# First cross-attention of a decoder: from a rolled loop over batches to an unrolled stream of tiles, its result kept in SBUF

**Trace summary.** How to read it: one execution, slowest core, us unless ns; L and a number is a source line. 1 busy time by engine, 2 the same in 40 slices (tenths; PEclk the granted TensorE clock), 3 DMA queues, 4 the chain that set the end, 5 groups by cost and what they waited for, 6 DMA issues and landing times. The chain is left out here.

```text
span 1609.2 us, 23346 instructions
## 1 busy us (share of the span) xinstructions
PE 1231.3 (77%) x7412; PEld 710.3 (44%) x7442; DVE 1103.1 (69%) x2072; ACT 872.1 (54%) x1426; POOL 928.5 (58%) x963
## 2 busy tenths in 40 slices
PE   4689889989987398999863677269999999456542
PEld 2234433444432254566562576135555555234421
DVE  1699999989989336888815366456776766258772
ACT  3786687687684023444411466126666666346663
POOL 1688989989878302443415355286666661136664
PEclk9799999999999779999965899679999999755565
DMA  4131231231230300000064300100000000100000
GB/s 130 69 105 41 79 112 47 78 112 47 72 106 7 80 0 15 21 22 28 14 145 179 91 24 26 45 11 11 15 15 15 15 9 8 34 20 19 16 14 20
DMA packets 70442, 77.19 MB, mean 48 GB/s; under 512 B 9376, under 2 KB 59232, under 8 KB 69824
## 3 DMA queue, kind: packets, MB, share of 16 engines
q1 hardware_dynamic: 66880, 69.23, 14.3%
q0 software_dynamic: 2304, 4.79, 0.8%
q10 hardware_dynamic: 1152, 1.85, 0.3%
HBM read 59.71 MB, written 16.14 MB: 47 GB/s over the span
## 5 line engine op out<-in xcount | busy, mean ns | idle before, releaser
L656 POOL TENSOR_TENSOR mb_g<-mb_h,mb_crep 128x1024 f32<-128x1024 f32 x128 | 300.3, 2357 | 61.7 <-DVE mb_h L587 53.0
L587 DVE TENSOR_TENSOR_SCAN mb_h<-mb_dA,mb_dBx 128x1024 f32<-128x1024 f32 x128 | 291.4, 2276 | 9.4 <-issue 8.6
L350 PE MATMUL mb_yps<-mb_g,mb_ident 128*128 128x512 f32 x512 | 252.3, 617 | 28.3 <-POOL mb_g L656 28.2
L580 DVE TENSOR_TENSOR mb_dBx<-mb_du,mb_dBx 128x1024 f32<-128x1024 f32 x128 | 154.8, 1210 | 39.8 <-POOL mb_du L688 32.6
L460 ACT ACTIVATE mb_dA<-mb_dl,mb_a_neg 128x510 f32<-128x510 f32 x256 | 166.4, 710 | 24.1 <-DVE mb_h L587 23.8
L1933 DVE TENSOR_REDUCE sa_mx<-sa_mps 128x3 f32<-128x384 f32 x256 | 130.5, 551 | 54.7 <-PE sa_mps L1743 52.5
L1860 ACT ACTIVATE sa_p<-sa_sps 128x384 f32<-128x384 f32 x256 | 112.2, 493 | 95.5 <-PE sa_sps L1759 93.8
L350 PEld LDWEIGHTS mb_yps<-mb_g,mb_ident 128*128 128x128 f32 x512 | 97.6, 194 | 123.5 <-issue 69.5
L990 POOL TENSOR_TENSOR xa_e<-xa_e,xa_rc 128x1024 f32<-128x1024 f32 x32 | 60.2, 1902 | 113.6 <-DVE xa_rc L965 113.6
L337 PE MATMUL mb_dBx<-mb_bc,mb_sel 128*128 128x512 bf16 x234 | 73.7, 391 | 15.9 <-DVE mb_h L587 14.7
L2589 POOL TENSOR_SCALAR tl_hq<-tl_hr 128x512 bf16<-128x512 f32 x32 | 61.5, 1921 | 18.2 <-ACT tl_hr L2358 16.2
(11 more groups left out here) (369 smaller groups left out, 3024.5 us busy)
## 6 DMA issues: line engine op xcount, KB each, us to landing
mb_crep<-mb_c_rows SPq DMA_DIRECT2D x64, 512.0 KB, 4.0
ff_w<-ff_w_w SPq DMA_DIRECT2D x2, 2048.0 KB, 12.9
x_sorted<-ff_xs SPq DMA_DIRECT2D x1, 2640.0 KB, 17.9
ff_xs<-x_sorted SPq DMA_DIRECT2D x10, 264.0 KB, 5.3
mb_xt<-x SPq DMA_DIRECT2D x8, 256.0 KB, 4.2
x<-mb_xo SPq DMA_DIRECT2D x8, 256.0 KB, 2.3
xa_xt<-x SPq DMA_DIRECT2D x16, 128.0 KB, 2.1
x<-xa_xo SPq DMA_DIRECT2D x16, 128.0 KB, 1.8
```

The lines of the kernel that those rows point to most:

```text
L350: m = pe.matmul(yps[:], ident[:], g[S % R][:, e, :], start=False, stop=(i == Q - 1 and e == 1))
L580: V.tensor_tensor(dBx[S % RP][:], du[j][:].unsqueeze(1).broadcast_to([P, 2, N]), dBx[S % RP][:], ALU.mult).then_inc(dBx_done, 1)
L587: V.tensor_tensor_scan(h[S % R][:].rearrange("p e n -> p (e n)"), dA[S % R][:].rearrange("p e b t -> p (e b t)"), dBx[S % RP][:].rearrange ...
L656: G.tensor_tensor(g[S % R][:], h[S % R][:], crep[:, 2 * i:2 * i + 2, :], ALU.mult).then_inc(g_done, 1)
```

**Old kernel.**

| | before |
|---|---|
| time of the kernel, median of 3 | 1613.86 us |
| the profiled execution: time | 1611.13 us |
| the profiled execution: span | 1609.2 us, 23346 instructions |
| busy over the whole span, PE / DVE / ACT / POOL | 77% / 69% / 54% / 58% |
| first weight load issued for the cross-attention | 547.46 us |
| folds of the weights | 561.1 to about 576 us |
| keys of all batches | 576.0 to about 607 us |
| first and last scores | 610.3 and 797 us |
| one batch on TensorE, from its transposes of x to the next ones | 694.15 to 706.30 us, idle 0.93 to 1.17 us |
| one batch's residual and statistics on VectorE | 694.39 to 695.74 us |
| first transfer issued and first matmul of the switch feed-forward | 817.71 and 825.53 us |

**Reference program.**

```python
def _L0_xattn_ref(query, context, w_q, w_kv, w_out, b_out):   # 16 heads of 64
    q = query @ w_q                                # 16 x 256 x 1024
    k, v = jnp.split(context @ w_kv, 2, axis=-1)   # context: 16 x 64 x 96
    ...
    scores = jnp.einsum('bhqd,bhkd->bhqk', q, k) * 64 ** (-0.5)
    attn = jax.nn.softmax(scores, axis=-1)
    out = jnp.einsum('bhqk,bhkd->bhqd', attn, v)
    return out.transpose(0, 2, 1, 3).reshape(B, NQ, 1024) @ w_out + b_out

x = _layernorm(x + _L0_xattn_ref(x, ctx_768, ...), axis=-1)
x = _layernorm(x + _L0_ffn_ref(x, ...), axis=-1)
```

**Change tried.** The cross-attention's loop is written out over 32 tiles, one tile per step on every engine. The weights are laid out on 128 partitions (two heads side by side) and are waited for in pairs of transfers. The values are computed for two batches by one matmul with 128 context rows; a copy of the context with the two batches of each pair swapped (ctxS) serves the odd heads, and ScalarE takes the result out in two halves of 64 partitions. The keys of batches 8 to 15 are built in the first eight tiles of the stream, two heads per tile, and all keys are taken out of PSUM in strided pieces by ScalarE (in the setup by VectorE as well). The addition of epsilon is now on GpSimd and the normalisation on ScalarE, writing into an SBUF tensor that the switch feed-forward reads. The core of the diff:

```diff
-def xattn0_stage(nc, x_in, x_out, w):
+def xattn0_stage(nc, x_in, x, w):
...
+    U, I = B, NTILE
+    XR, ER, PR, VR = 3, 3, 2, 6
+    HALF = B * S // 2
+    K1 = NH // 2
...
+        wqT = s.sb("wqT", [P, PAIRS, P])
+        wkT = s.sb("wkT", [P, PAIRS, DC])
+        wvT = s.sb("wvT", [P, PAIRS, DC])
+        wo = s.sb("wo", [P, PAIRS, D])
         ctxT = s.sb("ctxT", [DC, B * S])
+        ctxS = s.sb("ctxS", [DC, B * S])
...
+        xt = [s.sb(f"xt{k}", [P, NT, D]) for k in range(XR)]
+        xb = [s.sb(f"xb{k}", [P, NT, D]) for k in range(4)]
+        xT = [s.sb(f"xT{k}", [P, T]) for k in range(2)]
+        vp = [s.sb(f"vp{k}", [P, PAIRS, D]) for k in range(VR)]
+        e = [s.sb(f"e{k}", [P, NH, S]) for k in range(ER)]
+        mx = [s.sb(f"mx{k}", [P, NH]) for k in range(2)]
+        sm = s.sb("sm", [P, NH])
+        rc = [s.sb(f"rc{k}", [P, NH]) for k in range(2)]
+        pT = [s.sb(f"pT{k}", [P, PAIRS, P]) for k in range(PR)]
+        r = [s.sb(f"r{k}", [P, NT, D]) for k in range(2)]
         stats = s.sb("stats", [P, NT, 6])
...
+        def past(eng, sem, n):
+            if n > 0:
+                eng.wait_ge(sem, n)
+        def parts_before(i):
+            return 2 + sum(1 for j in range(min(i, I)) if j % 2 == 0 and j // 4 + 1 < U // 2)
+        def part_at(i):
+            return i % 2 == 0 and i // 4 + 1 < U // 2
...
+            for dst, src in ((wqT, w["wqT"]), (wkT, w["wkT"])):
+                sp.dma_start(dst[:], src).then_inc(q_ld, 16)
+            for dst, src in ((wvT, w["wvT"]), (wo, w["wo"])):
+                sp.dma_start(dst[:], src).then_inc(v_ld, 16)
+            for dst, src in ((ctxT, w["ctxT"]), (ctxS, w["ctxS"])):
+                sp.dma_start(dst[:], src).then_inc(c_ld, 16)
+            for dst, src in ((ident, w["ident"]), (bias, w["bias"])):
+                sp.dma_start(dst[:], src).then_inc(o_ld, 16)
+            for u in range(U):
+                if u >= XR:
+                    sp.wait_ge(xb_done, u - XR + 1)
+                    sp.wait_ge(xT_mm, u - XR + 1)
+                sp.dma_start(xt[u % XR][:], x_in[u]).then_inc(x_ld[u % XR], 16)
+            sp.wait_ge(xo_done, U)
...
+            rows = [slice(DH * n, DH * n + DH) for n in range(2)]
+            pe.wait_ge(q_ld, 32)
+            for g in range(4):
+                for a in range(2):
+                    for n in range(2):
+                        pe.matmul(banks[2 * g + n][0:DC, a * P:(a + 1) * P], wkT[rows[n], 2 * g + a, :],
+                                  wqT[rows[n], 2 * g + a, :], start=True, stop=True)
+            pe.wait_ge(v_ld, 32)
+            for g in range(4):
+                for a in range(2):
+                    for n in range(2):
+                        m = pe.matmul(banks[2 * g + n][0:DC, 2 * P + a * P:2 * P + (a + 1) * P],
+                                      wvT[rows[n], 2 * g + a, :], wo[rows[n], 2 * g + a, :], start=True, stop=True)
+                m.then_inc(m_mm, 1)
+            pe.wait_ge(c_ld, 32)
+            for h in range(NH):
+                if h % 4 == 0:
+                    pe.wait_ge(m_act, h // 4 + 1)
+                    pe.wait_ge(m_dve, h // 4 + 1)
+                if h == 0:
+                    pe.wait_ge(m_act, 3)
+                    pe.wait_ge(m_dve, 3)
+                if h >= KB:
+                    pe.wait_ge(*((k_act, (h - KB) // 2 + 1) if h % 2 == 0 else (k_dve, (h - KB) // 2 + 1)))
+                pe.matmul(banks[h % KB], mT[:, h, :], ctxT[:, 0:HALF], start=True, stop=True).then_inc(k_mm, 1)
+            pe.wait_ge(o_ld, 32)
+            def turn_x(u):
+                pe.wait_ge(x_ld[u % XR], 16 * (u // XR + 1))
+                past(pe, xT_ev, u)
+                past(pe, k1_ev, min(2 * u - 0, K1) if u > 0 else 0)
+                for t in range(NT):
+                    m = pe.transpose(xps[:, t * P:(t + 1) * P], xt[u % XR][:, t, :], ident[:])
+                m.then_inc(xT_mm, 1)
+            def scores(i):
+                u, q = divmod(i, 2)
+                pe.wait_ge(xT_ev, u + 1)
+                past(pe, sub_done, i - 1)
+                if u >= U // 2:
+                    pe.wait_ge(k1_ev, NH)
+                for c in range(2):
+                    m = pe.matmul(sps[q][:, c, :], xT[u % 2][:, q * P:(q + 1) * P], kall[:, u, 8 * c:8 * c + 8, :],
                                   start=True, stop=True)
+                m.then_inc(s_mm, 1)
+            def later_keys(h, turned):
+                pe.wait_ge(xT_ev, turned)
+                past(pe, k1_ev, h)
+                pe.matmul(xps[:], mT[:, h, :], ctxT[:, HALF:2 * HALF], start=True, stop=True).then_inc(k1_mm, 1)
+            def turn_weights(i):
+                pe.wait_ge(norm_done, i + 1)
+                past(pe, pT_ev, i)
+                pe.wait_ge(v_ev, 2 * parts_before(i + 2))
+                for a in range(PAIRS):
+                    m = pe.transpose(tp[:, a // 4, (a % 4) * P:(a % 4 + 1) * P],
+                                     e[i % ER][:, 2 * a:2 * a + 2, :].rearrange("p h s -> p (h s)"), ident[:])
+                m.then_inc(pT_mm, 1)
+            def values(n, turned):
+                p, odd = divmod(n, 2)
+                past(pe, v_ev, 2 * n)
+                past(pe, pT_ev, turned)
+                src = (ctxT, ctxS)[odd]
                 for c in range(2):
+                    m = pe.matmul(tp[:, c, :], src[:, 2 * p * S:2 * p * S + P], wvo[:, odd, 4 * c:4 * c + 4, :],
                                   start=True, stop=True)
+                m.then_inc(v_mm, 1)
+            def outward(i):
+                u, q = divmod(i, 2)
+                pe.wait_ge(pT_ev, i + 1)
+                if q == 0:
+                    past(pe, r_done, u)
+                for a in range(PAIRS):
+                    m = pe.matmul(ops[:, q * D:(q + 1) * D], pT[i % PR][:, a, :], vp[u % VR][:, a, :],
+                                  start=(a == 0), stop=(a == PAIRS - 1))
+                m.then_inc(out_mm, 1)
+            pe.wait_ge(k_act, K1)
+            pe.wait_ge(k_dve, K1)
+            pe.wait_ge(m_act, 4)
+            pe.wait_ge(m_dve, 4)
+            turn_x(0)
+            values(0, 0)
+            values(1, 0)
+            for i in range(I + 3):
+                if i < I:
+                    scores(i)
+                if i < K1:
+                    later_keys(2 * i, i // 2 + 1)
+                if 2 <= i < I + 2:
+                    turn_weights(i - 2)
+                if 3 <= i:
+                    outward(i - 3)
+                if i < K1:
+                    later_keys(2 * i + 1, i // 2 + 1)
+                if part_at(i) and i < I:
+                    values(parts_before(i), max(i - 1, 0))
+                if i % 2 == 1 and i // 2 + 1 < U:
+                    if i < K1:
+                        pe.wait_ge(k1_ev, 2 * i + 2)
+                    turn_x(i // 2 + 1)
...
+            def store_keys(bank, first, h):
+                src = bank.rearrange("p (u s) -> p u s", s=S)
+                A(kall[:, first:first + 8:2, h, :], src[:, 0::2, :], ACT.Copy)
+                return A(kall[:, first + 1:first + 8:2, h ^ 1, :], src[:, 1::2, :], ACT.Copy)
+            for h in range(0, NH, 2):
+                sc.wait_ge(k_mm, h + 1)
+                store_keys(banks[h % KB], 0, h).then_inc(k_act, 1)
+            def take_x(u):
+                sc.wait_ge(xT_mm, u + 1)
+                past(sc, s_mm, 2 * (u - 1))
+                A(xT[u % 2][:], xps[:, 0:T], ACT.Copy).then_inc(xT_ev, 1)
+            def later_keys(h):
+                sc.wait_ge(k1_mm, h + 1)
+                store_keys(xps[:], 8, h).then_inc(k1_ev, 1)
+            def take_values(n):
+                p, odd = divmod(n, 2)
+                sc.wait_ge(v_mm, n + 1)
+                past(sc, out_mm, 2 * (2 * p + 2 - VR))
+                for t in range(2):
+                    half = slice(S * t, S * t + S)
+                    A(vp[(2 * p + (t ^ odd)) % VR][half, :, :], tp[half, :, :].rearrange("p c (a d) -> p (c a) d", d=D),
+                      ACT.Copy).then_inc(v_ev, 1)
+            def take_weights(i):
+                sc.wait_ge(pT_mm, i + 1)
+                past(sc, out_mm, i - PR + 1)
+                A(pT[i % PR][:].rearrange("p a t -> p (a t)"), tp[:].rearrange("p c t -> p (c t)"),
+                  ACT.Copy).then_inc(pT_ev, 1)
+            def exp(i):
+                sc.wait_ge(sub_done, i + 1)
+                A(e[i % ER][:], e[i % ER][:], ACT.Exp, scale=SCALE).then_inc(exp_done, 1)
+            def normalise(u):
+                k = u % 2
+                sc.wait_ge(shift_done, u + 1)
+                for t in range(NT):
+                    a = A(x[:, NT * u + t, 0:D], r[k][:, t, :], ACT.Identity, bias=shift[k][:, t:t + 1],
+                          scale=rstd[k][:, t:t + 1])
+                a.then_inc(xo_done, 1)
+            take_x(0)
+            take_values(0)
+            take_values(1)
+            for i in range(I + 5):
+                if i >= 1 and part_at(i - 1) and i - 1 < I:
```

(130 more changed lines are left out.)

163 lines of the change are left out of this document (24 added, 139 removed).

**Outcome.** Change in run time: -1.6%.

The changed kernel takes 1586.7 us (median of four runs, 1581.66 to 1588.44) against 1613.08 us for the kernel before (four runs, 1608.05 to 1614.35): a ratio of 0.9837, 95% interval 0.9805 to 0.9869, so 26 us less, with 21 to 31 us inside the interval. The profiled execution has a span of 1579.7 us. The predicted 1587 us is met, but not by the steps that led there.

What follows compares the result with a forecast made beforehand. TensorE was taken to pace the cross-attention before, and VectorE, with the exponential open, the stream after. A gain of 28 - 3 + 2 = 27 us gave 1587 us, range 1572 to 1600.

Steps and rivals of the forecast that it cites:

- 13 us for this step: Start of the cross-attention: folds begin once the first two weights are in, so the keys start 13 us earlier.
- the half of the keys that left the setup: Setup of the cross-attention: half the keys leave it, 15 us less before the first scores.
- charged the stream 8 us: First eight tiles of the stream, carrying 14 us of keys: 6.9 us a tile, against 5.9 for the other 24.
- the pace of the stream: Cross-attention stream: VectorE needs 5.8 to 5.9 us a tile, more than TensorE's 5.05.
- 5.05 us a tile: TensorE in the stream: 11.05 us a batch without idle, less half of the 1.94 us of values.
- let VectorE pace the stream at 5.9 us a tile: Stream: maximum and subtraction 2.5 us, exponential 1.1, sum and reciprocal 1.52, residual and statistics 0.67; 5.8 to 5.9 a tile.
- the exponential standing open: Stream: nothing lies between a tile's subtraction and its sum on VectorE, so ScalarE's exponential adds 1.1 us a tile.
- The stream from first scores to the end: Cross-attention stream: 197 us of tiles plus 14 us of tail, 211 against 208 us before, 3 us lost.
- The store and the loads between the stages: Between cross-attention and switch feed-forward: leaving out the store and the loads saves 2 to 3 us.
- 28 forecast: Start of the cross-attention: earlier folds (13 us) and fewer keys in the setup (15 us) bring first scores 28 us earlier.
- the prediction's 27 us: Whole kernel: 28 us from the start, less 3 lost in the stream, plus 2 between the stages.

**Why the prediction's number held, and which of its steps did not.**

The main cause of the measured gain is the start of the cross-attention. Its first product of the keys came 12.4 us after its first load instead of 28.5 us, 16.1 us earlier, because the folds of the weights ran under the transfers and two heads at a time. Made to wait for all transfers, the folds put keys and first scores 6.1 us later (39.6 against 33.5 us for the scores): that much is the overlap. In that run all weights had landed 11.9 us after the first load, 1.8 us sooner than before, with the new layout on 128 partitions; no run shows that layout alone. The other 8 us are the folds' own speed: 64 instructions took 14.9 us before, all at half clock, and 6.5 us after. At the same half clock the first 32 took 3.5 us (548.04 to 551.56) instead of about 7, half of 14.0 us of busy time. That two heads share the array's rows is argued from this; no run undid it alone, and the two heads' products also go to two PSUM banks in turn, which they did not before. The prediction had 13 us for this step, so its size was low by 3 us: it gave the earlier start as the reason, and nothing for folds that run faster.

The count of the half of the keys that left the setup was near (13.7 us measured, 15 forecast), but it was worth nothing. The prediction charged the stream 8 us for them (eight tiles at 6.9 and not 5.9 us), and let the rest run in room beside a slower VectorE. There was no such room: with all keys put ahead of the stream the start was 13.7 us longer and the stream 14.5 us shorter.

The step that failed is the pace of the stream, in both its terms. The prediction said that TensorE needs 5.05 us a tile, since values for two batches at once halve 1.94 us of work. They don't: before, the two halves of 64 columns ran side by side, eight instructions in 1.94 us, and the new form takes 1.72 to 1.88 us for four of 128 columns. TensorE needs 5.58 us a tile, and with two waits for ScalarE's copies a pair of tiles takes 12.15 us, exactly a batch's time before. With the old form of the values put back a pair took 11.79 us, as the copy on ScalarE took 1.02 instead of 2.06 us and fitted under the scores. The Trainium skill's page "TensorEngine Tiling (Array Packing)", section "Theoretical Speedup", gives up to 2x for a dimension of up to 64; the traces agree here, both with the values' columns and with the folds' rows.

The prediction then let VectorE pace the stream at 5.9 us a tile, with the exponential standing open between a tile's subtraction and its sum. The exponential did stand open: VectorE waited 13.4 us for it in the 50 us from 690 us on. But that chain was not the one that set the pace. With the exponential put ahead of the copy of x, so that VectorE waited a third less for it, the pair stayed at 12.15 us and VectorE waited for scores instead. With half of the values' matmuls left out and nothing else lightened, the pair fell to 11.50 us. The figure of 5.9 was near the measured 6.07 by accident: VectorE's chain alone was counted too long, with spacings read where it handled two tiles at once. In the changed kernel it is 6.10 us from one tile's maximum to the next one's (694.54 to 700.64), with 1.1 us of the exponential's late start in it, so about 5.0 us, and half a residual on top makes 5.5. That is an estimate of VectorE's own pace from these rows, and it is just under TensorE's 5.58.

The stream from first scores to the end was put at 211 us and took 219.0. The first eight tiles took 62.0 instead of 55 us: at full swing a pair with its keys took 15.85 us, 7.9 a tile and not 6.9, and about 3 us more were lost at half clock (the same eight tiles took 58.9 us in two other kernels, at full clock). The rest, 157.0 against 156 us, agrees only in its sum: 24 tiles at 6.07 us are 146 and not 142 us, and the tail was 11 and not 14. So the stream lost 11.6 us against before, not 3.

The store and the loads between the stages were put at 2 to 3 us: with both put back the way from the last normalisation to the feed-forward's first matmul took 10.3 instead of 7.5 us. That step was right.

The measured steps sum to 29.4 - 11.6 + 1.6 = 19.4 us: the first scores come 29.4 us sooner after the first load (28 forecast), the stream takes 11.6 us longer, and the wait for the feed-forward's first matmul is 1.6 us shorter. That is under the 26 us of the medians and just under their interval. In the two profiled executions, 29.5 us apart, the remainder lies in parts that the change does not touch. The state-space block ended 5.3 us earlier, with the same code, and in eight traces the cross-attention after it began at 539.7 to 542.1 us three times and at 546.6 to 548.7 us five times. The routing took 12.8 instead of 19.1 us by its clock, and by the experiments that is not the change's doing: four kernels that also kept the result in SBUF, and differ in the cross-attention alone, had 19.0 us. The stages after it took back about 2 us. A profiled execution that had the late beginning and the long routing, as the kernel before had, bears this out: the kernel with all keys ahead of the stream, whose cross-attention takes what the changed one's does (251.7 and 252.4 us), had a span 21.3 us shorter than before's. So the prediction's 27 us was some 6 to 8 us too much for the change itself (21.3 or 19.4 us in its place), and the number was helped by luck: executions in which other stages fell short. That the medians hold such a share is argued from profiled executions; how often each kernel meets the short routing, and whether the change shifts that, was not settled.

**What to carry to other kernels.**

Before a matmul is widened to save work, look at how its narrow form runs: if twice as many instructions of half the width take the same time, as here, the halves already share the array, and widening only changes how the result has to be copied out. Moving work from a setup into a stream pays only where the engine that does it has room in the stream; for an engine that paces both it is a move without gain. And a long wait on an engine is no proof that its chain sets the pace: turn one order round, or lighten one engine, and see whether the period moves.

**What the runs showed of the hardware that was not expected.**

TensorE's clock did not rise in some stretches of unbroken work. In the kernel before it stood at half (1.2 GHz) from 825.5 to 846 us, in the routing, with TensorE busy 20.2 of 20.5 us. In the changed kernel, with the same kind and number of instructions, it rose to 2.4 GHz 3.3 us after the first matmul, and this was worth 6.3 us. Six of eight traces show the long form. The Trainium skill's page "TensorE: Matmul & The Clock Gate", section "What's actually happening", calls the number of slow matmuls at the start run-variable; the traces agree that the moment varies, and the stretch at half clock here is 20 us long.

In the sizes seen here a copy of ScalarE out of PSUM costs by the elements of a partition and not by the number of partitions: 64 x 1024 and 128 x 1024 both took 1.02 us, 96 x 256 and 128 x 256 both 0.38 us. Taking the values out in two halves of the partitions doubled that cost.
